# Squares summed per head by matmul before the bf16 split, in an attention and feed-forward kernel

## What was changed

The squares go, whole and in f32, into a tile of their own. Two f32 matmuls with a 0/1 selection matrix (0.25 for the side of k) sum them over the 8 rows of each head, into 16 rows for q and 16 for k in `pm`. Only these sums are split in three levels, beside q and k in the same tiles `rest` and `parts_sb`. ScalarE writes the first level of the sums and the second level of everything, GpSimd the third level for both batches. Each distance matmul has 78 operand rows (72, 3 and 3). The store of the parts becomes four stores. The orders on TensorE, ScalarE, VectorE and GpSimd are rewoven; those of the first two steps and of the prologue (not shown) likewise.

```diff
-KINDS = 2
-PLANES = KINDS * LEVELS
 L = LEVELS * DH
 PROD_ROWS = LEVELS * L
-ROWS = PROD_ROWS + 2 * L
+ROWS = PROD_ROWS + 2 * LEVELS
...
+        HEADSUM = 32 + H
+        squares = sb("squares", [PART, 2, T])
+        head_sel = sb("head_sel", [PART, 2, H])
+        rest = sb("rest", [PART, VALS + T])
+        parts = sb("parts_sb", [PART, LEVELS, VALS + T], BF16)
...
-                rows = parts_dram[bass.ds(g, 1)].rearrange("o l (i h) t -> (o l i) (h t)", i=DH)[:, c0:c1]
-                qs, ks = rows[0:PLANES * DH, :], rows[PLANES * DH:2 * PLANES * DH, :]
+                rows = parts_dram[bass.ds(g, 1)].rearrange("o s l (i h) t -> (o s l i) (h t)", i=DH)[:, c0:c1]
+                sums = sums_dram[bass.ds(g, 1)].rearrange("o s l h t -> (o s l) (h t)")[:, c0:c1]
+                qs, ks = rows[0:L, :], rows[L:2 * L, :]
                 n = c1 - c0
-                dsts = [qop[b][0:PROD_ROWS, c0:c1], qop[b][PROD_ROWS:PROD_ROWS + L, c0:c1], kop[b][PROD_ROWS + L:ROWS, c0:c1]]
-                srcs = [qs[0:L, :].unsqueeze(1).to_broadcast([L, LEVELS, n]), qs[L:2 * L, :], ks[L:2 * L, :]]
+                dsts = [qop[b][0:PROD_ROWS, c0:c1], qop[b][PROD_ROWS:PROD_ROWS + LEVELS, c0:c1],
+                        kop[b][PROD_ROWS + LEVELS:ROWS, c0:c1]]
+                srcs = [qs[0:L, :].unsqueeze(1).to_broadcast([L, LEVELS, n]), sums[0:LEVELS, :], sums[LEVELS:2 * LEVELS, :]]
...
-                vg_to, parts_to = addressed(sp, vg_dram[bass.ds(g, 1)].rearrange("o p n -> (o p) n"),
...
-                sp.dma_start(parts_to, parts[:, :, :, :, :].rearrange("p s k l t -> p (s k l) t")).then_inc(parts_out, 16)
+                for side in range(2):
+                    sp.dma_start(parts_dram[g, side].rearrange("l p t -> p l t"),
+                                 parts[:, :, side * T:(side + 1) * T]).then_inc(parts_out, 16)
+                for side in range(2):
+                    sp.dma_start(sums_dram[g, side].rearrange("l h t -> h l t"),
+                                 parts[32 * side:32 * side + H, :, VALS:VALS + T]).then_inc(parts_out, 16)
...
-                nc.gpsimd.tensor_tensor(parts[:, :, :, 2, :], rest[:, :, :, :], parts[:, :, :, 1, :],
-                                        ALU.subtract).then_inc(split_ok, 1)
+                nc.gpsimd.tensor_tensor(parts[:, 2, :], rest[:, :], parts[:, 1, :], ALU.subtract).then_inc(split_ok, 1)
...
+            def step(s, u, k, half):
+                w = wts[1 - u]
+                p, e = has_p(k), has_e(k)
+                units = held(pool, *[(s - 1) * UNITS + n + 1 for n in range(UNITS)])
+                now = (s + 1) * GB
+                if p:
+                    split_third(now + 1)
+                if e:
                     square(k, w, units, 0)
                     square(k, w, units, 1)
                     square(k, w, units, 2)
                     square(k, w, units, 3)
                     square(k, w, units, 4)
-                split_third(now)
-                if k == 1:
+                if p:
+                    split_third(now + 2)
+                if e:
                     square(k, w, units, 5)
                     square(k, w, units, 6)
...
                 if not is_first(g):
-                    act.wait_ge(parts_out, 16 * g)
-                nc.scalar.activation(parts[:, :, 0, 0, :], pm_qk, ACT.Copy)
-                nc.scalar.activation(parts[:, :, 1, 0, :], pm_qk, ACT.Square)
-                nc.scalar.activation(rest[:, :, 1, :], pm_qk, ACT.Square).then_inc(hi_ok, 1)
+                    act.wait_ge(parts_out, 16 * STORES * g)
+                nc.scalar.activation(parts[:, 0, 0:VALS], pm[:, 0:VALS], ACT.Copy)
+                nc.scalar.activation(squares[:, :, :], pm_qk, ACT.Square).then_inc(hi_ok, 1)
+
+            def sums_first(t, b):
+
+                act.wait_ge(sums_mm, t * GB + b + 1)
+                nc.scalar.activation(parts[0:HEADSUM, 0, VALS:VALS + T], pm[0:HEADSUM, 0:T], ACT.Copy).then_inc(sums_hi, 1)
+
+            def split_second(t, b):
+
+                act.wait_ge(rest_ok, t * GB + b + 1)
+                nc.scalar.activation(parts[:, 1, :], rest[:, :], ACT.Copy).then_inc(second_ok, 1)
...
                     normalise(s + 1, 1)
                 if e:
                     ln(t, w, 0)
-                    ln(t, w, 1)
-                    ln(t, w, 2)
                 if p:
                     evict_xT(act, by_scalar, s + 1, 0)
                     load_next_x(s + 1, 0, None if k is None else k + 1)
+                if e:
+                    ln(t, w, 1)
+                if p:
+                    qk_evict(s + 1, 0)
+                if e:
+                    ln(t, w, 2)
+                if p:
+                    sums_first(s + 1, 0)
                 if a and k != 2:
                     evict_sums(act, by_scalar, s - 2, 0, A_MAIN[0])
                 if e:
                     ln(t, w, 3)
                 if p:
-                    qk_evict(s + 1, 0)
-                if e:
-                    sig(t, w, 0)
+                    split_second(s + 1, 0)
                 if p and k != 2:
                     evict_vg(act, by_scalar, s + 1, 0)
                 if e:
-                    sig(t, w, 1)
+                    sig(t, w, 0)
                 if p:
                     evict_xT(act, by_scalar, s + 1, 1)
                     load_next_x(s + 1, 1, None if k is None else k + 1)
                 if e:
+                    sig(t, w, 1)
+                if p:
+                    qk_evict(s + 1, 1)
+                if e:
                     sig(t, w, 2)
+                if p:
+                    sums_first(s + 1, 1)
                 if a and k != 2:
                     evict_sums(act, by_scalar, s - 2, 1, A_MAIN[1])
-                if p:
-                    qk_evict(s + 1, 1)
                 if e:
                     sig(t, w, 3)
+                if p:
+                    split_second(s + 1, 1)
...
-            def project_vg(t, b):
+            def head_sums(t, b):
                 g = t * GB + b
                 pe.wait_ge(hi_ok, g + 1)
                 pe.wait_ge(qk_read, g + 1)
+                if is_first(g):
+                    pe.wait_ge(sel_ok, 1)
+                for side in range(2):
+                    last = nc.tensor.matmul(pm[32 * side:32 * side + H, 0:T], head_sel[:, side, :], squares[:, side, :],
+                                            start=True, stop=True)
+                last.then_inc(sums_mm, 1)
+
+            def project_vg(t, b):
+                g = t * GB + b
+                pe.wait_ge(rest_ok, g + 1)
...
                     weigh(s - 2, u, 0, half, 0, 2, A_MAIN[0])
+                if p:
+                    x_transpose(s + 1, 0)
                 distances(s, 0, 0, 2)
                 if f:
                     project_out(s - 3, 1 - u, 16 * (half - (1 - u)), f_set)
                 if p:
-                    x_transpose(s + 1, 0)
+                    project_qk(s + 1, 0)
                 distances(s, 0, 2, 4)
                 if a:
                     weigh(s - 2, u, 0, half, 2, 4, A_MAIN[0])
-                distances(s, 0, 4, 6)
-                if p:
-                    project_qk(s + 1, 0)
+                distances(s, 0, 4, 5)
+                if p:
+                    head_sums(s + 1, 0)
+                distances(s, 0, 5, 6)
                 if a:
                     tokens_first(s - 2, 0, A_MAIN[0])
-                distances(s, 0, 6, 8)
+                distances(s, 0, 6, 7)
+                if p:
+                    project_vg(s + 1, 0)
+                distances(s, 0, 7, 8)
                 if a:
                     weigh(s - 2, u, 1, half, 0, 2, A_MAIN[1])
-                if p:
-                    project_vg(s + 1, 0)
                 if f:
                     q_transpose(s - 3, f_set)
                 distances(s, 1, 0, 1)
                 if f:
                     feed_forward(s - 3, f_set)
+                if p:
+                    x_transpose(s + 1, 1)
                 distances(s, 1, 1, 2)
-                if p:
-                    x_transpose(s + 1, 1)
                 if a:
                     weigh(s - 2, u, 1, half, 2, 4, A_MAIN[1])
-                distances(s, 1, 2, 3)
                 if p:
                     project_qk(s + 1, 1)
-                distances(s, 1, 3, 5)
+                distances(s, 1, 2, 5)
+                if p:
+                    head_sums(s + 1, 1)
                 if a:
                     tokens_first(s - 2, 1, A_MAIN[1])
-                distances(s, 1, 5, 6)
+                distances(s, 1, 5, 7)
                 if p:
                     project_vg(s + 1, 1)
...
 
             def split_values(t, b):
                 dve.wait_ge(hi_ok, t * GB + b + 1)
-                nc.vector.tensor_tensor(rest[:, :, 0, :], pm_qk, parts[:, :, 0, 0, :], ALU.subtract).then_inc(qk_read, 1)
-
-            def split_squares(t, b):
-                dve.wait_ge(hi_ok, t * GB + b + 1)
```

(134 more changed lines are left out.)

34 lines of the change are left out of this document (14 added, 20 removed).

## The program it belongs to

```python
q2 = jnp.sum(Q * Q, axis=-1, keepdims=True)
k2 = jnp.sum(K * K, axis=-1, keepdims=True)
sq = q2 + jnp.swapaxes(k2, -1, -2) - 2.0 * jnp.einsum('bhqd,bhkd->bhqk', Q, K)
dist = jnp.sqrt(jnp.maximum(sq, 0.0))
W = (SHEP_EPS + dist) ** (-SHEP_P)
W = W / (SHEP_EPS + jnp.sum(W, axis=-1, keepdims=True))
return jnp.einsum('bhqk,bhkd->bhqd', W, V)
...
P = jnp.einsum('btd,ed->bte', Xn, W_in) + b_in       # Xn: X normalised
O = (G * A).transpose(0, 2, 1, 3).reshape(b, t, d)
return X + jnp.einsum('btd,ed->bte', O, W_out) + b_out
...
x = _layernorm(x + attn(x))
x = _layernorm(x + int8_matmul(x, rhs))
```

## Where the time went without the edit

| | |
|---|---|
| median of 3 runs | 471.91 us (471.59 to 472.09) |
| the profiled execution | 470.46 us |
| its span in the trace | 468.7 us |
| mean granted TensorE clock | 0.796 |
| busy: TensorE, VectorE, ScalarE, GpSimd | 320.1, 398.0, 330.9, 242.0 us |
| share of VectorE and of DMA in the chain that ended last | 49%, 16% |
| HBM read, written | 36.31, 19.14 MB |
| GpSimd third-level split, 128x1024, 7 calls | mean 2137 ns |

### One profiled run, no edit

How to read it: one execution, slowest core, us unless ns; L and a number is a source line. 1 busy time by engine, 2 the same in 40 slices (tenths; PEclk the granted TensorE clock), 3 DMA queues, 4 the chain that set the end, 5 groups by cost and what they waited for, 6 DMA issues and landing times.

```text
span 468.7 us, 5891 instructions
## 1 busy us (share of the span) xinstructions
PE 320.1 (68%) x2152; PEld 169.9 (36%) x2152; DVE 398.0 (85%) x804; ACT 330.9 (71%) x263; POOL 242.0 (52%) x80
## 2 busy tenths in 40 slices
PE   1676877398785777948578857688489454866951
PEld 0233333134444433424245423354245222433530
DVE  5694788996994999898995999879998999978486
ACT  2235478679998678977499575987499944997713
POOL 5200014929589366582919467390938796019000
PEclk9999999559896868777596677977688669695975
DMA  7167558277586506670086503871077700200001
GB/s 220 49 199 194 162 134 217 80 212 204 130 200 183 152 0 187 187 180 14 23 204 202 140 0 103 198 206 49 2 188 200 178 0 1 72 22 2 22 2 45
DMA packets 48307, 55.84 MB, mean 119 GB/s; under 512 B 2257, under 2 KB 39893, under 8 KB 45398
## 3 DMA queue, kind: packets, MB, share of 16 engines
q1 hardware_dynamic: 43942, 53.36, 42.3%
q10 hardware_dynamic: 4336, 2.10, 1.7%
HBM read 36.31 MB, written 19.14 MB: 118 GB/s over the span
## 4 chain that ended last, share of the span: by engine, by line
DVE 49%; PE 21%; DMA 16%; SPq 6%; issue 5%; ACT 2%; ACTq 0%; DVEq 0%
DVE wts L993 12%; DMA kop<-parts 11%; DMA parts<-parts_sb 5%; SPq L367 4%; PE sq_ps L740 4%; DVE parts_sb L968 4%; DVE rest L964 3%; DVE small L1034 3%; PE av_ps L776 3%; PE fm L803 3%; DVE parts_sb L974 3%; PE pm L709 2%; PE fm L804 2%; DVE small L1033 2%; DVE fm L1100 2%
## 5 line engine op out<-in xcount | busy, mean ns | idle before, releaser
L471 POOL TENSOR_TENSOR wts<-wts 128x2048 f32<-128x2048 f32 x54 | 202.7, 3783 | 62.2 <-ACT wts L580 62.2
L993 DVE TENSOR_SCALAR wts<-sq_ps 128x1024 f32<-128x1024 f32 x128 | 152.4, 1215 | 22.5 <-PE sq_ps L740 22.5
L740 PE MATMUL sq_ps<-qop,kop 120*128 120x256 bf16 x512 | 100.5, 343 | 80.0 <-DVE wts L993 56.9
L575 ACT ACTIVATE wts<-wts 128x4096 f32<-128x4096 f32 x32 | 114.1, 3608 | 4.3 <-DVE wts L993 4.1
L580 ACT ACTIVATE wts<-wts 128x4096 f32<-128x4096 f32 x32 | 115.2, 3618 | 0.3
L740 PEld LDWEIGHTS sq_ps<-qop,kop 120*128 120x128 bf16 x512 | 51.6, 116 | 123.1 <-DVE wts L993 66.2
L776 PE MATMUL av_ps<-wts,vg 128*9 128x256 f32 x960 | 77.5, 481 | 7.1 <-DVE o L1009 7.0
L476 POOL TENSOR_TENSOR parts_sb<-rest,parts_sb 128x1024 bf16<-128x1024 f32 x7 | 15.0, 2137 | 102.2 <-DVE parts_sb L968 102.2
L776 PEld LDWEIGHTS av_ps<-wts,vg 128*9 128x9 f32 x960 | 27.6, 108 | 49.2 <-issue 28.2
L545 ACT ACTIVATE parts_sb<-pm 128x512 bf16<-128x512 f32 x16 | 9.5, 594 | 34.7 <-PE pm L710 23.9
L720 PE MATMUL pm<-w_vg,xnT 128*128 128x256 f32 x64 | 27.6, 521 | 9.2 <-DVE rest L960 9.2
(11 more groups left out here) (157 smaller groups left out, 449.9 us busy)
## 6 DMA issues: line engine op xcount, KB each, us to landing
parts<-parts_sb SPq DMA_DIRECT2D x16, 768.0 KB, 4.2
kop<-parts SPq DMA_DIRECT2D x60, 192.0 KB
qop<-parts SPq DMA_DIRECT2D x15, 576.0 KB
vg<-vg_stage SPq DMA_DIRECT2D x16, 272.0 KB, 4.5
vg<-vg SPq DMA_DIRECT2D x8, 544.0 KB, 9.5
qop<-parts SPq DMA_DIRECT2D x15, 192.0 KB
xres<-in_L_attn_X SPq DMA_DIRECT2D x8, 256.0 KB, 9.2
xin<-in_L_attn_X ACTq DMA_DIRECT2D x14, 128.0 KB, 3.6
```

The lines of the kernel that those rows point to most:

```text
L471: nc.gpsimd.tensor_tensor(a, a, a, ALU.mult).then_inc(w_pool, n)
L575: nc.scalar.activation(a, a, ACT.Ln, scale=LN_SCALE).then_inc(ln_ok, 1)
L740: last = nc.tensor.matmul(sq_ps[p % 2][:, c:c + T], kop[b][:, h * T + n * PART:h * T + (n + 1) * PART], qop[b][:, h * T:(h + 1) * T], star ...
L993: nc.vector.tensor_scalar(wts[u][:, at:at + PAIR], sq_ps[p % 2][:, :], SQ_FLOOR, None, ALU.max).then_inc(sq_ok, 1)
```

## Expected

VectorE was taken to set the pace in the steady steps. Half of its freed time, 24 us over six steps, plus 2 us from the fill and smaller loads gave 472 - 26 = 446 us, range 430 to 464.

## Measured

The edit cost 6.3% of the run time.

The changed kernel takes 502.08 us (501.02 to 502.87, 4 runs) against 472.00 us before (471.59 to 472.81, 4 runs): ratio 1.0634, 95% interval 1.0608 to 1.0659. It is slower by 30 us. Its profiled span is 499.2 us against 468.7.

What follows compares the result with a forecast made beforehand.

Steps and rivals of the forecast that it cites:

- VectorE sets the pace: In the steady steps VectorE is busiest: 38.41 of the 40 us from 200 to 240 us, ScalarE only 26.00.
- The work taken from VectorE, 66.7 us, and the 6 us added: VectorE loses squares' subtraction (22.7 us), second-level copy (23.4), first batches' third level (20.6); gains 16 subtractions of 0.4 us.
- VectorE falls by 60 us: Over the whole span VectorE's busy time falls by about 60 us, from 398 to some 338 us.
- ScalarE gains 10 us, TensorE 17, GpSimd 11: Added busy time: ScalarE net 10 us, to 341; TensorE 17 us for two f32 matmuls per batch; GpSimd some 11.
- The smaller loads give 2 us: Operand loads shrink from 1536 to 1200 KB a batch; the last load wait on the chain, 9.45 us, may give 2.
- Half of the freed time, 4 us a step, shortens the step: About 8 us a step leave VectorE over six steady steps; half, 4 us, comes back each step, 24 us in all.
- The slower side as named, each hop queued, 5 us more a step, near 480 us: Longer chain, hops queued behind logarithms or sigmoids, delays TensorE's projection and next operands 5 us in six steps; slower: 0.10.

## Afterwards

### Why the prediction was wrong

The prediction was 446 us, faster; the kernel took 502.08 us, slower by 30.1 us.

**The main cause.** In every steady step, for the second of its two batches, TensorE stands at the new head sums until VectorE has made the remainder of q and k (their f32 value less the first bf16 level), and VectorE has that one queued behind seed and cubic of a norm, small instructions of 4 columns that work towards its reciprocal square root. Those waits were 11.7 to 13.3 us in each of steps 3 to 6, and ScalarE stood 10.6 to 12.6 us behind TensorE. Most of each wait is time in which these small instructions were themselves held while GpSimd squared: in step 4 three of them took 2.88, 3.52 and 2.50 us instead of 0.16, which is 8.4 of the 11.7 us, and with most of GpSimd's squares left out the wait was 3.3 us. With the remainder moved ahead of the norm on VectorE, and nothing else altered, the kernel took 480.43 us: 21.7 of the 30.1 us were this (the 502.08 us was not measured again beside it), and in the traces steps 4 and 5 went from 58.93 and 59.46 us to 53.51 and 54.01. With the remainder left late and less work queued behind it on TensorE and ScalarE it took 488.76 us.

**Step by step.**

- *VectorE sets the pace.* It was read from the stretch from 200 to 240 us, where VectorE was busy 38.41 of 40 us. Over the whole of steps 4 and 5 of the kernel before it was busy 50.67 of 54.95 and 47.94 of 54.33 us, so a part of each step was already waits.
- *The work taken from VectorE, 66.7 us, and the 6 us added.* Right: the added subtraction, the remainder of the sums on 48x256, has a mean of 407 ns against an estimate of 0.4 us, 6.5 us in all.
- *VectorE falls by 60 us.* It fell by 31, from 398.0 to 366.9. This term was mis-sized. In the kernel before, part of the splits' time was already waiting for GpSimd (a 128x512 subtraction took 0.68 us free and 3.95 held). When they went, instructions of 4 columns came to stand in GpSimd's busy stretch: the six of the norms' seed and cubic took 37.0 us in all before and 59.7 us after, 22.7 of the 29 us that are missing.
- *ScalarE gains 10 us, TensorE 17, GpSimd 11.* ScalarE gained 8.9 us. The head sums keep TensorE busy for 14.5 us, near the 17 by luck: the sum counted two records of 0.539 us a batch, the trace has four of 0.542 us that overlap. TensorE as a whole gained 6.1 us. GpSimd's third-level splits rose by 11.2 us (15.0 to 26.2), but its squares fell by 10.0 (202.7 to 192.7). None of these engines' work set the time.
- *The smaller loads give 2 us.* TensorE's 22.1 us of waits for operand loads vanished, far more than the 2 us, but other waits ended later, and the time shows no gain from it. Whether the smaller loads or the longer steps did away with the waits was not told apart.
- *Half of the freed time, 4 us a step, shortens the step.* This is the step that failed. Steps 4 and 5 grew from 54.95 and 54.33 to 58.93 and 59.46 us. The share of busy time told which engine had the most work, but a step ran on hand-overs between engines. The one hop that the sum should have priced was the remainder's place in VectorE's order: before, 9.2 us of TensorE's waits were for it in the whole run, and only the projection of V and the gate stood behind it on TensorE; after, 63.9 us, with five crossings between engines behind it (head sums, first level, remainder, second level, third level).
- *The slower side as named, each hop queued, 5 us more a step, near 480 us.* It was nearest to what happened: the steps grew by 4 to 10 us. But the queue that mattered was VectorE's norm, not ScalarE's logarithms and sigmoids, and 0.10 was too small a chance for a change that adds so many crossings. Its sum does not come out either: 5 us in six steps with the freed time left idle is 472 + 30 = 502 us, not 480. That this is the measured time is luck, as the hold was another.

**Why order, and not only work.** With most of GpSimd's squares left out the changed kernel took 451.54 us and the kernel before 406.80. The same work with both remainders of the second batch ahead and one TensorE group moved took 422.65 us: 28.9 of 44.7 us were order. These are single runs, and beside the first two the kernel before varied by 16.8 us, so the other 15.9 us are not clear of that spread. In one step of the traces (step 5) 3.5 us stay, 44.35 against 40.85, and ScalarE has 1.5 us more work in it; the rest (longer path or order elsewhere) was not told apart. Nor were the 8.5 us by which the kernel with one instruction moved stays above 472 us; its trace puts 5.2 us ahead of step 3 and 7.3 us into step 3.

**GpSimd's part.** With the squares whole, those same three moves gave 510.31 us. There VectorE's norm instructions ended with GpSimd's, one for one, at 254.1, 255.7 and 259.3 us, and VectorE was busy 54.38 of 60.57 us. So of the orders tried, the one that is best without GpSimd's squares is the worst with them. The Trainium skill, page "SBUF — State Buffer", section "Who interferes with whom", says that VectorE and GpSimd share a pair of ports held for a whole instruction, which VectorE needs in a two-port mode, or with two inputs in SBUF against a GpSimd instruction that reads SBUF. By that rule the traces agree: VectorE's clamps of the distances, which read PSUM, keep their 1.21 us beside GpSimd's squares, and the remainder of q and k, one input in PSUM, its 0.68 us, while the norm's 4-column instructions with all operands in SBUF rise from 0.16 to 3.52 us. The norm's statistics, with one input in SBUF, are not held: four took 0.86 us beside the squares.

**The clock's part.** It is small. After 11.72 us of idle time the four head-sum matmuls of the second batch took 1.04 us; those of the first batch, after 0.59 us, took 0.61. The windows of the changed kernel show the granted clock there; from 254 to 260 us it is the lower of the two levels, 1.2 of 2.4 GHz:

```profile
241.00:254.00 13.00, 0.73 (x6) 0.46 (x8) 12.83 (x12) 3.32 (x1) 10.39 (x3) 0.60 0.11 23
254.00:260.00 6.00, 4.59 (x20) 2.74 (x17) 1.17 (x4) 4.79 (x3) 0.00 (x0) 0.50 0.00 0
```

TensorE had been busy 0.73 of 13 us. With the remainder moved ahead the head sums took 0.61 us in steps 3, 5 and 6 and 0.82 in step 4, so the wait cost them about 0.4 us a step. The eight transposes behind them took 1.97 us, and so they did with the remainder moved, at a granted clock of 0.50 as well (292.7 to 294.8 us), so theirs is not the price of this wait. Nor does the granted clock alone set these times: from 30.9 to 32.1 us it was 1.00, and the head sums took 1.04 us there too.

### What to carry to other kernels

Before counting an engine's freed time as gain, follow each new hand-over to its place in the in-order stream of the engine that must answer, and price the instructions that stand ahead of it there at their slowest in the trace, not at their mean. Where GpSimd works for 3.6 us at a time, a VectorE instruction of the kinds held here (two inputs in SBUF, or a scalar operation from SBUF to SBUF) may cost up to that, however small: keep such instructions out of the path between two other engines. And after moving one hop, read the trace again, since an earlier hop also moves GpSimd's busy stretch.

### What the runs showed of the hardware

- An elementwise instruction of 128x4 elements from SBUF to SBUF on VectorE takes 0.16 us alone and up to 3.52 us beside a GpSimd instruction of 3.6 us; it ends within 0.1 us of GpSimd's. Several in a row are held each in turn, for one GpSimd instruction each, not once for all. Batch statistics of 128 columns read from SBUF are not held (0.86 us for four beside GpSimd's squares).
- Fewer operand rows hardly change a matmul: 78 rows took 339 ns on average against 343 ns for 120, both 256 columns in bf16 at a varying clock.
- A batch's parts go out in four stores in place of one of 768 KB, which took 4.2 us from issue to landing. Each of the two of 192 KB took 2.3 us (median of 32), each of the two of 24 KB 2.0 us; when the last of the four landed was not measured.
